# The preparation ordered anew, with expert work moved to the fetch, in a gated cross-attention and expert layer

## The diff under test

The slabs come in another order. The eight row tiles are normalised in two halves, on VectorE in place of GpSimd; their transposes take turns with the weight products in banks 0 to 3 and are copied to `xT`. Rounding works by batch of 256 tokens and half of the features, all four kinds in one piece: the two pieces of batch 0 in the preparation, the other six in items 2, 4 and 9 to 12. Both blocks of the context share one power, have banks of their own, and their keys are split on GpSimd. The transposes of item 0 stand ahead of the last two weight products, the normalisation of item 1 stands inside item 0, as do the first split of the projection's weights and the last value slab. At the end, the first tile of the shared network's second half stands in the fetch, its second tile ahead of the last blocks' end, block 0's transposes stand ahead of the last `down` of the first half, and the sums are read in the order 2, 3, 0, 1. Three more chunks of expert weights are split ahead of the blocks.

```diff
-SLABS = ((K_CK, 0), (K_CK, 1), (K_CV, 1), (K_CV, 0), (K_Q, 0), (K_V, 0), (K_K, 0), (K_QX, 0),
-         (K_Q, 1), (K_QX, 1), (K_Q, 2), (K_QX, 2), (K_K, 1), (K_Q, 3), (K_QX, 3), (K_V, 1))
+SLABS = ((K_CK, 0), (K_CK, 1), (K_Q, 0), (K_K, 0), (K_QX, 0), (K_CV, 1), (K_CV, 0), (K_V, 0),
+         (K_Q, 1), (K_QX, 1), (K_K, 1), (K_Q, 2), (K_QX, 2), (K_Q, 3), (K_QX, 3), (K_V, 1))
+TOKENS = NW, NW + 1
+BANKS = (0, 1, 2, TOKENS[0], 3, 4, 8, 9, 10, 11, TOKENS[1], 12, 13, 14)
+QUANT_ITEMS = {2: (1, 0), 4: (1, 1), 9: (2, 0), 10: (2, 1), 11: (3, 0), 12: (3, 1)}
...
+        yb = sb("yb", [P, C, 4, S], BF16)
...
-        x1 = xn[:, :, :].rearrange("p a b -> p (a b)")[:, 0:NT * H]
+        kxn = plo[:, 2048:6144].bitcast(F32)
+        x1 = [xn[:, h, 0:4 * H].rearrange("p (n d) -> p n d", n=4) for h in range(2)]
+        xT = stage[:, :].rearrange("p (c n) -> p c n", c=C)
...
+            def bank_free(v):
+
+                if v >= 0:
+                    n, c = BANKS[v // 2], v % 2
+                    if n < NW:
+                        pe.wait_ge(s["wlo_done"], unit(n, c) + 1)
+                    else:
+                        pe.wait_ge(s["ln_out"], 2 * (n - NW) + c + 1)
+
+            def ln_transposes(h):
+                pe.wait_ge(s["x1_done"], 4 * h + 4)
+                for c in range(C):
+                    v = turn(TOKENS[h], c)
+                    bank_free(v - 4)
+                    for n in range(4):
+                        last = nc.tensor.transpose(bank(v % 4, P, n * P), x1[h][:, n, c * P:(c + 1) * P], ident)
+                    last.then_inc(s["lnT_ps"], 1)
...
             pe.wait_ge(s["ld_cst"], 16)
             weight_product(0)
             weight_product(1)
+            weight_product(2)
+            pe.wait_ge(s["ctx_hi"], 1)
+            pe.wait_ge(s["ctx_lo"], 1)
+            pe.wait_ge(s["wlo_done"], 4)
             context_keys(0)
+            ln_transposes(0)
+            context_keys(1)
+            weight_product(3)
             weight_product(4)
+            context_transposes(0)
+            context_transposes(1)
+            pe.wait_ge(s["v_hi"], 4)
+            pe.wait_ge(s["v_lo"], 4)
             context_values(0)
-            context_transposes(0)
-            weight_product(6)
-            context_keys(1)
+            weight_product(8)
             context_values(1)
-            weight_product(7)
-            context_transposes(1)
-            ln_transposes(1)
-            ln_transposes(0)
-            weight_product(8)
             weight_product(9)
...
-            pe.wait_ge(s["y1_done"], 8)
-            for kind, n in ((0, 4), (1, 7), (2, 6)):
-                pe.wait_ge(s["quant"], 5 + kind)
+            pe.wait_ge(s["quant"], 2)
+            pe.wait_ge(s["vx_lo"], 2)
+            for kind, n in ((0, 2), (2, 3), (1, 4)):
                 pe.wait_ge(s["wlo_done"], unit(n, 1) + 1)
                 project(0, (kind,), 4, fresh=True)
-            pe.wait_ge(s["quant"], 8)
             pe.wait_ge(s["v_lo"], 6)
             project(0, (3,), 4, fresh=True)
             weight_product(10)
             weight_product(11)
+            ln_transposes(1)
             weight_product(12)
+            pe.wait_ge(s["xn_done"], 1)
+            pe.wait_ge(s["vraw_done"], 1)
+            transpose_heads(0, 0, 2, 4)
+            transpose_heads(0, 2, 2, 4, 5)
+            transpose_heads(0, 8, 1, 1, 4)
             weight_product(13)
             weight_product(14)
             pe.wait_ge(s["wlo_done"], 2 * len(turned))
+            pe.wait_ge(s["ln_out"], 4)
             project(1, (0, 2, 1, 3), fresh=True)
-            pe.wait_ge(s["xn_done"], 1)
-            transpose_heads(0, 0, 2, 4)
-            transpose_heads(0, 2, 2, 4, 3)
-            transpose_heads(0, 8, 1, 1, 4)
-            pe.wait_ge(s["ld_vx"], 16 * 4 * B)
-            pe.wait_ge(s["vraw_done"], 1)
+            pe.wait_ge(s["ld_vx"], 16 * 8)
             pe.wait_ge(s["aff_done"], 3)
             item(0, 0, first=True)
             item(1, 1)
...
-            pe.wait_ge(s["f_map"], 1)
             at_reg = {}
 
             def address(b):
                 at_reg[b] = pe.value_load(weight_at[0:1, b:b + 1], min_val=EBASE, max_val=EBASE + (E - 1) * EW)
 
-            address(0)
+            up(1, 0, 1)
             down(0, 1, 1)
-            down(0, 2, 0)
...
             block_transposes(0)
+            pe.wait_ge(s["f_map"], 1)
+            address(0)
+            down(0, 2, 0)
             block_transposes(1)
             for b in range(BLOCKS + 2):
                 if b < BLOCKS:
...
                     block_down(b - 2)
                 if b + 2 < BLOCKS:
                     block_transposes(b + 2)
+            pe.wait_ge(s["g_h"], BLOCKS)
+            up(1, 1, 0)
             pe.wait_ge(s["g_y"], BLOCKS)
-            up(1, 0, 1)
-            up(1, 1, 0)
             down(1, 0, 1)
             up(1, 2, 1)
             down(1, 1, 0)
             pe.wait_ge(s["f_diag"], 8)
-            for n in range(4):
-                if n % 2 == 0:
-                    pe.wait_ge(ld_y[2 + n // 2], 32)
-                for k in range(2):
-                    mm(bank(6 + n // 2, H, (n % 2) * H), diag[:, n, k, :], y_in[2 + n // 2][:, k, n % 2, :], False, False, skip_group_check=True)
+
+            def share_products(q):
+
+                pe.wait_ge(ld_y[q], 32)
+                for n in range(2 * q - 4, 2 * q - 2):
+                    for k in range(2):
+                        last = mm(bank(4 + q, H, (n % 2) * H), diag[:, n, k, :], y_in[q][:, k, n % 2, :], False, q == 3 and k == 1, skip_group_check=True)
+                return last
+
+            share_products(2)
             down(1, 2, 1)
+            share_products(3).then_inc(s["f_down"], 1)
...
+            def ln_out(h):
+                for c in range(C):
+                    act.wait_ge(s["lnT_ps"], 2 * h + c + 1)
+                    copy(xT[:, c, h * 512:(h + 1) * 512], bank(turn(TOKENS[h], c) % 4)).then_inc(s["ln_out"], 1)
+
+            def inputs_out(b, c):
+
                 act.wait_ge(s["inputs_ready"], 1)
-                act.wait_ge(s["lnT_ps"], 2 - c)
-                if n >= 4:
-                    act.wait_ge(s["quant"], n - 3)
-                copy(y1[n % 4], ps[:, 4 + 2 * c:6 + 2 * c, :].rearrange("p a b -> p (a b)"), scale=in_w[:, 2 * k + c:2 * k + c + 1],
-                     bias=in_b[:, 2 * k + c:2 * k + c + 1]).then_inc(s["y1_done"], 1)
+                act.wait_ge(s["ln_out"], 2 * (b // 2) + c + 1)
+                wait(act, "quant", 2 * b + c - 1)
+                for k in range(4):
+                    last = copy(yb[:, c, k, :], xT[:, c, b * S:(b + 1) * S], scale=in_w[:, 2 * k + c:2 * k + c + 1], bias=in_b[:, 2 * k + c:2 * k + c + 1])
+                last.then_inc(s["y1_done"], 1)
...
                 softmax(i, 1)
+                if i == 0:
+                    act.wait_ge(s["ld_vx"], 16 * 8)
+                    proj_split(0)
                 if transpose_next:
...
                 prob_out(i, 0)
+                if i == 0:
+                    straight_heads(15)
                 if project_next:
                     copy_v(i + 2, par)
+                if i in QUANT_ITEMS:
+                    inputs_out(*QUANT_ITEMS[i])
                 if transpose_next:
...
+            def clip(b, c):
+                dve.wait_ge(s["y1_done"], 2 * b + c + 1)
+                V.tensor_scalar(hb16[:, c, :, :], yb[:, c, :, :], NUDGE, TOP, ALU.mult, ALU.min).then_inc(s["clip_done"], 1)
+
+            def nearest(b, c):
+                dve.wait_ge(s["clip_done"], 2 * b + c + 1)
+                V.tensor_scalar(hb16[:, c, :, :].bitcast(U16), hb16[:, c, :, :].bitcast(U16), MAGIC, MAGIC, ALU.add, ALU.subtract).then_inc(s["rounded"], 1)
+
+            def lower(b, c):
+                dve.wait_ge(s["rounded"], 2 * b + c + 1)
+                V.tensor_scalar(xq[:, :, c, b * S:(b + 1) * S], hb16[:, c, :, :], -TOP, None, ALU.max).then_inc(s["quant"], 1)
...
             w_tail(0)
+            token_stats(0)
             w_tail(1)
             dve.wait_ge(s["ctx_hi"], 1)
             V.tensor_tensor(clo, cT, chi, ALU.subtract).then_inc(s["ctx_lo"], 1)
+            token_rows(0)
+            w_tail(2)
             context_sums(0)
-            token_stats()
+            token_stats(1)
+            context_sums(1)
+            context_eps()
+            clip(0, 0)
+            clip(0, 1)
+            nearest(0, 0)
+            nearest(0, 1)
+            lower(0, 0)
+            lower(0, 1)
+            context_normalise(0)
+            context_normalise(1)
+            w_tail(3)
             w_tail(4)
-            context_normalise(0)
             context_value_tails(0)
-            w_tail(6)
-            key_split_tails(0)
-            context_sums(1)
             context_value_tails(1)
-            context_normalise(1)
-            w_tail(7)
-            dve.wait_ge(s["kxT_ps"], 2)
-            quantise(0)
-            quantise(2)
-            key_split_tails(1)
-            quantise(4)
```

(191 more changed lines are left out.)

52 lines of the change are left out of this document (9 added, 43 removed).

## The program it belongs to

```python
# x (4, 256, 256); context (4, 64, 256); 16 query heads of 128 in 8 groups
ln_out = LN(LN(x))                        # second LN with weight and bias
q, k, qx = LN(fp8(ln_out / in_scale) @ W)  # per head of 128; v without the LN
core = softmax(q k / sqrt(128)) v          # 256 keys
xout = softmax(qx kx / sqrt(128)) vx       # 64 context keys, kx with LN, vx without
x = x + tanh(g_xattn) * fp8(concat(core, xout) / smooth) @ Wproj
z = LN(x)
scores = sigmoid(z @ w_router); top 2 of 8 experts, shares normalised
out = sum over the 2 experts of share * (silu(z @ w1) * (z @ w3)) @ w2     # F = 176
shared = (silu(z @ ws1) * (z @ ws3)) @ ws2                                 # F = 352
x = x + tanh(g_ffn) * (out + shared)
```

## Where the time went without the edit

| what | value |
|---|---|
| median of 3 runs | 548.48 us (543.45 to 548.61) |
| the profiled execution's own time | 548.76 us |
| its span | 547.0 us |
| TensorE matmul busy | 489.9 us (90%) |
| VectorE busy | 432.4 us (79%) |
| ScalarE busy | 384.9 us (70%) |
| GpSimd busy | 322.1 us (59%) |
| mean granted TensorE clock | 0.963 |

### Its profile

The page is one execution under the profiler, slowest core; times in us unless marked ns, Lnnn a source line. Parts: engine busy times, 40 slices in busy tenths (PEclk is TensorE's granted clock), DMA queues, the critical chain, the costliest instruction groups (busy, mean ns, idle before and its releaser), DMA issues.

```text
span 547.0 us, 12469 instructions
## 1 busy us (share of the span) xinstructions
PE 489.9 (90%) x4285; PEld 392.0 (72%) x4285; DVE 432.4 (79%) x967; ACT 384.9 (70%) x1066; POOL 322.1 (59%) x367
## 2 busy tenths in 40 slices
PE   5683975899999999999999999999999885789986
PEld 4362863788888888888888888888887752566755
DVE  3551956799999888888888999989999978586634
ACT  3552945898889777877788788878888764476641
POOL 0725016688777756676667667765777510787740
PEclk9786896999999999999999999999999999799999
DMA  8727351211121000000000000000111321454225
GB/s 265 215 60 194 84 187 33 78 46 41 40 66 53 1 2 1 2 2 1 3 2 1 1 3 1 2 1 2 40 40 37 120 78 40 106 170 96 87 79 181
DMA packets 16576, 33.61 MB, mean 61 GB/s; under 512 B 2973, under 2 KB 9633, under 8 KB 16514
## 3 DMA queue, kind: packets, MB, share of 16 engines
q1 hardware_dynamic: 14306, 27.69, 16.9%
q0 software_dynamic: 2208, 5.12, 3.3%
HBM read 25.46 MB, written 6.16 MB: 58 GB/s over the span
## 4 chain that ended last, share of the span: by engine, by line
PE 79%; DVE 9%; ACT 5%; POOL 3%; issue 2%; DMA 1%; DVEq 0%; SPq 0%; ACTq 0%; POOLq 0%
PE ps L381 62%; PE ps L480 6%; PE ps L531 5%; PE ps L537 2%; POOL xn L1711 2%; PE ps L734 2%; POOL rstd L1716 1%; DVE wlo L1140 1%; PE ps L715 1%; ACT q L779 1%; DVE xn L1214 1%; DMA ring<-in_wall 1%; DVE late L1449 1%; DVE var L1205 1%; DVE bn L1097 0%
## 5 line engine op out<-in xcount | busy, mean ns | idle before, releaser
L1731 POOL TENSOR_SCALAR late<-late,rinv 128x256 f32<-128x256 f32 x128 | 72.1, 575 | 73.9 <-DVE rinv L1246 73.9
L381 PE MATMUL ps<-whi,xq 128*128 128x128 f16 (+1 forms) x512 | 93.3, 249 | 5.9 <-DVE xn L1217 3.1
L381 PE MATMUL ps<-wlo,xq 128*128 128x128 bf16 (+1 forms) x512 | 89.8, 249 | 0.0
L1722 POOL TENSOR_TENSOR qklo<-q,late 128x512 bf16<-128x512 f32 x64 | 74.1, 1158 | 25.0 <-DVE late L1226 25.0
L904 ACT ACTIVATE late<-ps,negmax 128x256 f32<-128x256 f32 x128 | 59.5, 470 | 30.9 <-DVE negmax L1238 30.9
L1716 POOL TENSOR_TENSOR rstd<-var,mhalf 128x10 f32<-128x10 f32 x32 | 63.0, 1970 | 22.0 <-DVE var L1209 22.0
L779 ACT ACTIVATE q<-ps,aff 128x512 f32<-128x512 f32 (+2 forms) x98 | 71.2, 729 | 6.6 <-PE ps L436 5.2
L381 PE MATMUL ps<-late,vuse 128*128 128x256 f32 x256 | 67.8, 392 | 0.8 <-ACT late L779 0.8
L381 PE MATMUL ps<-phi,catq 128*128 128x256 f16 x256 | 57.7, 273 | 1.2 <-DVE catq L1280 1.2
L381 PEld LDWEIGHTS ps<-whi,xq 128*128 128x128 f16 x512 | 50.7, 99 | 10.4 <-issue 3.5
L381 PE MATMUL ps<-plo,catq 128*128 128x256 bf16 x256 | 57.6, 273 | 0.0
(11 more groups left out here) (211 smaller groups left out, 1339.3 us busy)
## 6 DMA issues: line engine op xcount, KB each, us to landing
ring<-in_wall SPq DMA_DIRECT2D x16, 512.0 KB, 3.8
ring<-in_ffn SPq DMA_DIRECT2D x11, 512.0 KB, 3.6
ring<-in_wp SPq DMA_DIRECT2D x8, 512.0 KB, 4.3
ring<-sums SPq DMA_DIRECT2D x8, 256.0 KB, 4.7
rows<-stage SPq DMA_DIRECT2D x2, 768.0 KB
x_sb<-in_x SPq DMA_DIRECT2D x2, 512.0 KB, 8.2
vxhi<-phi SPq DMA_DIRECT2D x8, 128.0 KB, 2.4
vxlo<-plo SPq DMA_DIRECT2D x8, 128.0 KB, 2.5
```

Source lines behind the costliest of these rows:

```text
L381: return nc.tensor.matmul(o, lhsT, rhs, start=start, stop=stop, **k)
L1722: PL.tensor_tensor(qklo[:, cols], q32[:, cols], qk[:, cols], ALU.subtract).then_inc(s["qlo_done"], 1)
L1731: last = PL.tensor_scalar(prob[:, cols], prob[:, cols], rinv[:, n:n + 1], 1.0, ALU.mult, ALU.mult)
```

## Forecast, written ahead of the run

The prediction took TensorE to bound the item loop, but not the preparation. Its sum was 548.5 - 18 (preparation) + 7 (loop: 4 for pieces, 3 for item 0) - 3.5 (end) = 534 us, range 526 to 543.

## Timing with the edit

Slower: a run takes 5.0% more time than it did.

The changed kernel takes 573.29 us (572.69 to 574.36), the kernel before 545.97 us beside it: a ratio of 1.0505, 95% interval 1.0429 to 1.0582. The forecast was 534 us. The loss lies in the items.

A forecast was written before the change was run, and what follows sets the result against it.

The forecast's parts named there:

- Pieces in the items: Item loop: six quantised pieces now run inside items, costing 0.5 to 1 us each, 4 us in all.
- Preparation: Ahead of the item loop: project(0) about 12 us sooner and about 6 us more of the gap gone, -18 us.
- +3 us for item 0: Item 0 of the loop: takes the last value slab and first projection split too, 3 us longer.
- The gap ahead of the items: Between project(1)'s end at 80.5 us and the work at 91.07 us: about 6 of 10.5 us go.
- The end: Kernel's end: one up product moves into the fetch's idle time, reads of expert sums are split, -3.5 us.
- The rival named: VectorE, ScalarE overfull delay items 0-12 over 1 us each; preparation queues keep half the gap: about 550 us; no separate chance.

## Looking back

### Why the prediction was wrong

**The main cause.** The change made the kernel slower (573.29 us against 545.97 us beside it) because of where six moved pieces of rounding work stand in the in-order queues of two engines, not because of their work. A piece is the rounding of one batch and half of the features: four copies on ScalarE, then three passes on VectorE. In each of six items VectorE's first pass of a piece stood ahead of the accumulation that frees the bank of TensorE's values, and waited 2.9 us for the four copies, which ScalarE made only then, themselves ahead of the second probability copy. TensorE stood still 3.0 us in each such item, and in five of the six then ran part of it at the lower clock; the step from one item to the next grew from 11.03 to between 14.95 and 16.98 us. With the rounding one item later and the copies behind the probability copies, all the work still in the items, the kernel took 546.84 us: 26.5 us less. The rounding one item later alone gave 559.23 us, the copies later alone 578.1 us. So the clip's wait for the copies came first, and the late probability copy limited second; the whole is gained only with both gone.

**Pieces in the items, forecast +4 us: the step that failed.** The forecast took the busy time of the passes (three of 0.43 us on VectorE, 1.10 us or more on ScalarE), held it against engines about nine tenths full, and gave 0.5 to 1 us an item. It never asked what stood behind each pass in its queue, nor what the first pass waited for. Measured +32.2 us in the stretch that holds the six (from item 3's squares to item 31's, 308.84 us before and 341.02 us after). The passes themselves took 0.43, 0.62 and 0.41 us, and the four copies 2.06 us, about twice the least that was named. Well placed, the same work costs 5.2 us (314.0 against 308.8 us), close to the 4 us forecast: the size was about right for the work and left out the wait. The Trainium skill, "TensorE: Matmul & The Clock Gate", section "Architectural detail: the array is 16× 32×32, not 1× 128×128", calls the queues of ScalarE and VectorE "strict FIFO"; the trace agrees: the accumulation starts at 122.83 us, behind the clip that began at 122.49 us after 2.90 us of idling.

**The clock, not in the forecast.** Over the 28 steps from 105.54 us TensorE is busy 322.05 us against 308.54 us before, with the same 2,974 matmuls: 13.5 of the 32.2 us. The other 18.7 us are its idle time. The next rows show one step: before, changed (twice: a slowed step, and the one of the six that kept its clock), and with the rounding one item later alone.

```profile
218.25:229.28 11.03, 11.03 (x112) 9.21 (x109) 9.54 (x20) 8.69 (x27) 7.32 (x10) 1.00 0.01 2
```

```profile
219.38:236.16 16.78, 13.75 (x113) 10.80 (x109) 11.73 (x23) 10.76 (x32) 7.58 (x10) 0.80 0.00 1
144.56:159.51 14.95, 11.29 (x112) 9.21 (x109) 11.59 (x24) 11.59 (x33) 8.55 (x10) 1.00 0.08 30
```

```profile
212.63:226.08 13.45, 11.24 (x112) 9.16 (x109) 10.74 (x23) 10.55 (x32) 7.32 (x9) 1.00 0.00 1
```

A mean of 0.80 is a mixture of the levels 2.4 and 1.2 GHz. Inside the slowed step the level changes as the next rows show. TensorE stands still from 223.5 to 226.49 us; the clock falls while it does, and is back at 1.00 only under work again.

```profile
224.38:225.38 1.00, 0.00 (x0) 0.00 (x0) 0.08 (x1) 1.00 (x3) 0.52 (x1) 0.99 0.00 0
225.38:226.38 1.00, 0.00 (x0) 0.00 (x0) 1.00 (x3) 1.00 (x3) 0.00 (x0) 0.50 0.00 0
232.38:233.38 1.00, 1.00 (x11) 0.90 (x10) 0.93 (x2) 0.92 (x4) 0.00 (x0) 1.00 0.00 0
```

Five of the six waits of 3.0 us brought such a fall and the sixth did not; with the rounding one item later alone, waits of up to 1.9 us brought none. The same page of the Trainium skill, section "What's actually happening", says that "the default state is throttled, and activity releases the throttle"; these rows agree, as the level falls in idleness and returns under work.

**Preparation, forecast -18 us, with +3 us for item 0.** Measured -4.05 us up to the squares of item 1, -7.6 us at those of item 2, and -2.4 us at those of item 3, with item 0's lengthening in it, where -15 us were forecast. Item 0's projection was forecast about 12 us sooner and starts 18.6 us sooner (61.91 to 43.35 us), but its squares only 11.8 us (64.76 to 52.95 us). They had waited 8.5 us in ScalarE's queue for three small tables, which the change itself had put behind three more slabs, the last of which waits for a weight product. VectorE's sum over the squares held the normalisation of the second half of the rows in turn, and TensorE waited 8.8 us for these. The forecast did not follow the queue of transfers. With the tables sent earlier the squares of item 0 start at 46.80 us, those of item 1 at 67.94 us (80.62 before), those of item 2 at 80.69 us (96.94 before, 16.3 us sooner), and the kernel took 566.5 us in place of 573.29.

**The gap ahead of the items, forecast 6 of 10.5 us.** The forecast took the work that TensorE starts at 91.07 us in the kernel before for item 0's scores. It is the first half of item 2's projection, which needs the banks that item 1's normalisation frees; the scores had run from 85.71 us. The scores now follow item 1's projection at once, but item 2's projection still waits 5.7 us for squares, sum, power and normalisation of item 1, so the gap shrank by 3.5 us (10.5 to 7.0). Item 0, with the last value slab and the first split of the output projection's weights in it, lengthened the next step from 11.00 to 16.18 us, 5.2 us where 3 were forecast. There TensorE waited 2.4 us for a probability copy that ScalarE made behind four passes of 0.76 us on the slab.

**The end, forecast -3.5 us.** The size came true: from the squares of item 31 to the last instruction 130.22 us became 126.04 us, 4.2 us less. No run separates the product moved into the fetch from the order of the reads.

**The rival named.** Slower at about 550 us through engines pushed past TensorE and through queues of the preparation. The direction was right. Its queues of the preparation did hold part of the gain, though it named other entries of them; for the items the mechanism was not: in the stretched step above VectorE is busy 11.73 of 16.78 us and ScalarE 10.76 us, less full than before. Both waited.

**Taken together.** With the pieces well placed and the tables early, the kernel took 540.37 us, ratio 0.9895 (0.9842 to 0.9948) to the kernel before. The idea was worth about 6.5 us of the 14.5 forecast; the places of the rounding, the copies and the tables cost 33 us (573.29 - 540.37).

### What to carry to other kernels

When work moves into a full pipeline, price its place before its size: list what stands behind each new instruction in its engine's queue, and what that instruction waits for. An instruction that consumes what another engine makes in the same item belongs one item later, and its producer behind whatever the busiest engine waits for. This holds for the queue of transfers too: a small table behind a load that waits for compute is as late as that compute. And a wait of the busiest engine can cost its clock too: in the changed kernel 3.0 us of standing still made a step up to 6.0 us longer.

### What the runs showed of the hardware

The price of these stalls was more than their length: 18.7 us of idling came with 13.5 us of slower matmuls. And it didn't grow evenly with the wait. Of six waits of 3.0 us five brought a fall of the clock and one brought none, so that the same wait made a step of 16.96 us and one of 14.95 us. With ScalarE's copies later and the rounding left in place TensorE waited longer in an item (25.4 us over six waits to 310 us, against 18.1 us), yet its mean clock in a stretched step was higher, 0.90 against 0.80, and the step 16.93 against 16.78 us:

```profile
222.86:239.79 16.93, 12.70 (x112) 10.22 (x109) 11.47 (x23) 10.76 (x31) 7.53 (x10) 0.90 0.00 1
```

Why the clock fell in some of these waits and not in others, and less in this step, was not tried.

Of what stays of the pieces' price, 5.2 us, one step shows where it comes from. With the rounding one item later and the copies behind the probability copies, VectorE is busy 11.35 of 12.04 us in it, while TensorE idles 1.07 us, 0.8 of it in a wait for VectorE's normalisation (`xn`).

```profile
217.62:229.66 12.04, 10.97 (x112) 9.16 (x109) 11.35 (x25) 10.46 (x32) 7.95 (x9) 1.00 0.01 3
```
